# GNN with two layers: GpSimd normalises its tile of the first node stage from mean and rstd, without VectorE's shift

### What is the reference?

```python
def _layernorm(x, axis=-1, eps=1e-05):
    m = jnp.mean(x, axis=axis, keepdims=True)
    v = jnp.var(x, axis=axis, keepdims=True)
    return (x - m) / jnp.sqrt(v + eps)

# first layer, node side: agg is the segment sum of the edge messages
out_s = agg_s @ W_out_s + skip_s
out_v = jnp.einsum('nmi,mk->nki', agg_v, W_out_v) + skip_v
fs = jax.nn.silu(out_s[:, :64])
gate = jax.nn.sigmoid(out_s[:, 64:96])
gv = gate[:, :, None] * out_v
y = concatenate([fs, gv.reshape(N, -1)], axis=-1)

x = _layernorm(x + _L0_gnn_ref(x, ...), axis=-1)   # first edge stage, first node stage
x = _layernorm(x + _L1_gnn_ref(x, ...), axis=-1)   # second edge stage, second node stage
```

### Which lines change?

In the first node stage GpSimd's tile (row 3 of each group) is normalised as (y - mean) * rstd, in place of y * rstd + shift, and waits for rstd instead of the shift. VectorE therefore prepares three shifts for each group in place of four. The tile of mean and variance lives longer, so it has three buffers in place of two, and VectorE waits for GpSimd's last use before it writes one again. The second node stage does what it did, with the three buffers.

```diff
+MV_RING = 3
...
-        node_mv = [sb("node_mv%d" % b, [P, J, 2]) for b in range(2)]
+        node_mv = [sb("node_mv%d" % b, [P, J, 2]) for b in range(MV_RING)]
...
                 t = s.plus(-3)
                 if t.exists:
                     b, j = t.slot(2), J - 1
-                    wait_apart(pool, L.shift_ready, t.n + 1)
-                    gp.tensor_scalar(L.x[t.slot(RING)][:, j, 0:D], node_y[t.slot(Y_RING)][:, j, :], node_rstd[b][:, j:j + 1],
-                                     node_shift[b][:, j:j + 1], ALU.mult, ALU.add).then_inc(L.last_normed, 1)
+                    pool.wait_ge(L.rstd_ready, t.n + 1)
+                    gp.tensor_scalar(L.x[t.slot(RING)][:, j, 0:D], node_y[t.slot(Y_RING)][:, j, :], node_mv[t.slot(MV_RING)][:, j, 0:1],
+                                     node_rstd[b][:, j:j + 1], ALU.subtract, ALU.mult).then_inc(L.last_normed, 1)
...
         def dve_mean(dve, L, t):
 
-            b = t.slot(2)
-            if L.k == 1 and t.back(2):
-                wait_apart(dve, L.varp_ready, t.n - 1)
-            wait_apart(dve, L.stats_ready, t.n + 1)
+            if t.back(MV_RING):
+                if L.k == 1:
+                    dve.wait_ge(L.varp_ready, t.n - MV_RING + 1)
+                else:
+                    dve.wait_ge(L.last_normed, t.n - MV_RING + 1)
+            dve.wait_ge(L.stats_ready, t.n + 1)
             for j in range(J):
-                last = nc.vector.bn_aggr(node_mv[b][:, j, :], node_stats[:, j, :])
+                last = nc.vector.bn_aggr(node_mv[t.slot(MV_RING)][:, j, :], node_stats[:, j, :])
             last.then_inc(L.mv_ready, 1)
...
                     if t.back(2):
                         dve.wait_ge(L.norm_ready, t.n - 1)
                         dve.wait_ge(L.last_normed, t.n - 1)
-                    for j in range(J):
-                        last = v.tensor_scalar(node_shift[b][:, j:j + 1], node_mv[b][:, j, 0:1], node_rstd[b][:, j:j + 1], -1.0,
+                    for j in range(J - 1):
+                        last = v.tensor_scalar(node_shift[b][:, j:j + 1], node_mv[t.slot(MV_RING)][:, j, 0:1], node_rstd[b][:, j:j + 1], -1.0,
                                                ALU.mult, ALU.mult)
                     last.then_inc(L.shift_ready, 1)
```

More of the change, by code:

```diff
@@ L856, in turn @@
                         act.wait_ge(L.shift_ready, t.n - 1)
-                    f(node_less[b][:, :], node_mv[b][:, :, 0], ACT.Copy, scale=-1.0)
-                    f(node_varp[b][:, :], node_mv[b][:, :, 1], ACT.Identity, bias=eps[:, :]).then_inc(L.varp_ready, 1)
+                    f(node_less[b][:, :], node_mv[t.slot(MV_RING)][:, :, 0], ACT.Copy, scale=-1.0)
+                    f(node_varp[b][:, :], node_mv[t.slot(MV_RING)][:, :, 1], ACT.Identity, bias=eps[:, :]).then_inc(L.varp_ready, 1)
                 t = s
@@ L1098, in turn @@
                         dve.wait_ge(L.rstd_ready, t.n - 1)
-                    v.tensor_scalar(node_varp[b][:, :], node_mv[b][:, :, 1], EPS, None, ALU.add).then_inc(L.varp_ready, 1)
+                    v.tensor_scalar(node_varp[b][:, :], node_mv[t.slot(MV_RING)][:, :, 1], EPS, None, ALU.add).then_inc(L.varp_ready, 1)
             run_turns(dve, GROUPS, RING, 4, 3, turn)
```

### What does the profiler show before the change?

The page is one execution under the profiler, slowest core; times in us unless marked ns, Lnnn a source line. Parts: engine busy times, 40 slices in busy tenths (PEclk is TensorE's granted clock), DMA queues, the critical chain, the costliest instruction groups (busy, mean ns, idle before and its releaser), DMA issues. The chain is left out here.

```text
span 2736.5 us, 59958 instructions
## 1 busy us (share of the span) xinstructions
PE 2374.3 (87%) x17856; PEld 2248.5 (82%) x17856; DVE 2129.3 (78%) x9263; ACT 1711.6 (63%) x3891; POOL 2198.9 (80%) x2335
## 2 busy tenths in 40 slices
PE   5989999866638999999987888888885999999997
PEld 5889999866537999999987888887884888888886
DVE  5767788744316999999996666666662999999998
ACT  3444555422216999999984444444441999999998
POOL 7842777877767999999996888888885888988987
PEclk9999999988778999999998999999997999999999
DMA  9997787866968999999974544454446899999994
GB/s 359 412 414 254 179 219 221 210 151 123 277 145 263 353 351 350 350 350 352 351 268 88 76 73 73 73 76 73 72 68 190 285 320 316 320 317 316 317 321 168
DMA packets 301618, 649.41 MB, mean 237 GB/s; under 512 B 40560, under 2 KB 112240, under 8 KB 293104
## 3 DMA queue, kind: packets, MB, share of 16 engines
q1 hardware_dynamic: 224912, 576.91, 60.0%
q0 software_dynamic: 75264, 67.79, 17.5%
q10 hardware_dynamic: 1120, 0.88, 0.1%
HBM read 338.00 MB, written 307.42 MB: 236 GB/s over the span
## 5 line engine op out<-in xcount | busy, mean ns | idle before, releaser
L480 POOL DMA_INDIRECT sums<-arena,sidx x392 | 638.6, 1629 | 278.8 <-issue 188.4
L771 PE MATMUL wide<-w_skip_s,same 128*128 128x96 f32 (+1 forms) x3136 | 588.5, 269 | 49.2 <-DVE arena L1125 49.0
L772 PE MATMUL wide<-w_skip_v,same 128*128 128x96 f32 x3136 | 627.2, 282 | 0.0
L891 ACT ACTIVATE arena<-arena,node_shift,node_rstd 128x160 f32<-128x160 f32 x1372 | 603.2, 508 | 13.5 <-POOL node_shift L615 8.5
L771 PEld LDWEIGHTS wide<-w_skip_s,same 128*128 128x128 f32 x3136 | 484.5, 191 | 89.3 <-issue 88.8
L772 PEld LDWEIGHTS wide<-w_skip_v,same 128*128 128x128 f32 x3136 | 476.1, 192 | 0.0
L500 POOL TENSOR_TENSOR node_rstd<-node_varp,minus_half 128x4 f32<-128x4 f32 x392 | 398.0, 1015 | 82.4 <-ACT node_varp L858 50.8
L807 ACT ACTIVATE wx<-wide 128x896 f32<-128x896 f32 (+1 forms) x196 | 164.3, 838 | 389.3 <-PE wide L659 389.3
L876 ACT ACTIVATE same<-wide 128x1024 f32<-128x1024 f32 x392 | 393.8, 1005 | 11.6 <-PE wide L750 11.6
L1038 DVE BATCH_NORM_STATS2 node_stats<-arena 128x6 f32<-128x160 f32 x1568 | 389.5, 308 | 0.1
L749 PE MATMUL wide<-ident,arena 128*128 128x128 f32 x1568 | 364.4, 273 | 3.4 <-DMA arena<-in_x_rows 2.5
(11 more groups left out here) (114 smaller groups left out, 5303.9 us busy)
## 6 DMA issues: line engine op xcount, KB each, us to landing
sums<-zeros SPq DMA_DIRECT2D x32, 2376.0 KB, 22.6
arena<-sums SPq DMA_DIRECT2D x196, 384.0 KB, 5.8
sums<-zeros SPq DMA_DIRECT2D x88, 724.5 KB
arena<-in_x_rows SPq DMA_DIRECT2D x196, 322.0 KB, 5.4
x_rows<-arena SPq DMA_DIRECT2D x196, 322.0 KB, 4.7
arena<-x_rows SPq DMA_DIRECT2D x196, 322.0 KB, 4.5
arena<-sums SPq DMA_DIRECT2D x196, 322.0 KB, 4.9
out_rows<-arena SPq DMA_DIRECT2D x196, 320.0 KB, 3.6
```

The source lines that it names most:

```text
L480: gp.indirect_dma_start(L.sums, bass.IndirectOffsetOnAxis(ap=L.sidx[:, 4 * q + tile:4 * q + tile + 1], axis=0), L.acc[q % ACC_SLOTS][:, po ...
L771: mm(o[:, j, 0:so], xT[:, j * P:(j + 1) * P], ws[:, 0:so], start=not summed, stop=not summed)
L772: last = mm(o[:, j, so:so + V3], xT[:, (J + j) * P:(J + j + 1) * P], wv[:, :], start=not summed, stop=not summed or j % 2 == 1)
L891: last = f(res[:, j, :], y[:, j, :], ACT.Identity, bias=node_shift[b][:, j:j + 1], scale=node_rstd[b][:, j:j + 1])
```

### How long did it take before?

| | |
|---|---|
| time, median of 3 runs | 2740.9 us (2739.83 to 2741.15) |
| the profiled execution | 2738.34 us, span 2736.5 us |
| busy share of the span | PE 87%, DVE 78%, POOL 80%, ACT 63% |
| first node stage, 1000 to 1300 us | PE 300.00, DVE 300.00, POOL 286.10, ACT 274.28 us busy; DMA share 1.00, 351 GB/s |

### What was expected?

The prediction took VectorE and GpSimd, both at 3.02 us a group, to bound the first node stage. Of the removed shift's 22.5 us it expected 0 to 2 to show: 2740.0 us, between 2728 and 2745.

### What happened to the run time?

The kernel now needs 3.0% more time.

The changed kernel takes 2825.33 us, median of 4 runs (2814.7 to 2828.84), against 2740.95 us before: slower, ratio 1.0305 with a 95% interval of [1.029, 1.032]. The profiled execution took 2828.84 us, span 2827.0 us.

The account below looks back on a forecast made before the run.

Parts of the forecast that it names:

- GpSimd keeps its work, so the time stays: First node stage: GpSimd keeps power, addition, tile, as many waits and its 0.14 us pause, so groups stay at 3.02 us.
- the strongest way to a slower end: First node stage: GpSimd's tile with subtract first costs 0.05 us more, 9.8 us over 196 groups, 2750.7 us; slower 0.12.
- One shift less is worth 0 to 2 us, because VectorE then waits for GpSimd: First node stage: VectorE drops to 2.90 us a group, then waits for GpSimd at 3.02; 0 to 2 us show.
- The 22.5 us of the shift: First node stage: one of VectorE's four shifts, 0.115 us, over 196 groups; showing in full, it would give 2718 us.
- VectorE and GpSimd have the same pace, and neither carries the other: First node stage: both engines pass a group every 3.02 us, each at that pace without following the other.
- the phase between the two engines: First node stage: GpSimd's tile starts 0.24 us before VectorE's variance instruction early, 0.21 us after it late.
- about full as well: First node stage: TensorE busy 300.00 of 300 us and DMA share 1.00.
- Edges and the second node stage do not move: Outside the first node stage: the kernel's edges and second node stage should keep their times.

### Why was the prediction wrong?

**The main cause.** The change gave GpSimd's tile, the normalising of row 3, a subtract. That made the tile 904 ns long in place of 476, on the engine whose turn sets the pace of the first node stage. The turn went from 3.02 to 3.46 us, and the tile's 0.429 us more, 196 times, is 84.1 us of the 84.4 us measured. It is shown from both sides. The kernel before took 2738.99 us on the chip of these runs; with only its pair of operations changed to subtract and multiply it took 2819.47 us, and the tile 909 ns. The changed kernel with multiply and add in place of subtract and multiply took 2737.15 us, and the tile 477 ns. It is the subtract and not the order: multiply and subtract took 904 ns, add and multiply 476 ns.

**GpSimd keeps its work, so the time stays: the step that failed.** The prediction took the tile's 0.48 us over to the new pair of operations without a reason, and it named a dearer tile only as the strongest way to a slower end, at 0.05 us a turn (2750.7 us). The way was right, the size was not: it was 0.43 us. The 0.05 us had no row behind it. The second node stage of the kernel before has GpSimd rows of the same instruction with other operations, and they warn that its price hangs on them (duration in ns as min/median/max, first and last start in us, forms):

```profile
L556 POOL TENSOR_SCALAR angle_turns<-angle_turns x25: 270/306/318, 2110.0 to 2706.4; 128x32 f32<-128x32 f32 x24, 128x16 f32<-128x16 f32 x1
```
```profile
L553 POOL TENSOR_SCALAR angle_turns<-angle_raw x25: 203/218/219, 2109.7 to 2704.8; 128x32 f32<-128x32 f32 x24, 128x16 f32<-128x16 f32 x1
```
```profile
L560 POOL TENSOR_SCALAR angle_part<-angle_turns x75: 252/289/301, 2110.4 to 2707.6; 128x32 f32<-128x32 f32 x72, 128x16 f32<-128x16 f32 x3
```

The first is a subtract alone, the second a multiply and an add, the third a multiply alone, all with fixed numbers as scalars and on the same 32 columns. The subtract alone took 88 ns more than the pair of multiply and add. Worked out per column that is 2.75 ns, and for 160 columns 440 ns, an estimate that comes within 12 ns of the 428 ns that the tile gained. That is luck: the multiply alone took 71 ns more than the same pair, by the same working 355 ns for 160 columns, and yet a multiply made no tile slow. So the rows do not give a rule, but a spread of 88 ns on a fifth of the tile's columns says that 0.05 us was not the most to fear.

**One shift less is worth 0 to 2 us, because VectorE then waits for GpSimd: right in what comes of it.** With the whole change in place except for the pair of operations the kernel was the same as before (ratio 0.9992, [0.9981, 1.0002]). The 22.5 us of the shift do not show. What the prediction had wrong is where VectorE started from: it waited for GpSimd already before the change.

**VectorE and GpSimd have the same pace, and neither carries the other: wrong.** GpSimd carries VectorE. The prediction read two things as proof of the opposite: VectorE has no idle time, and the phase between the two engines differs by 0.45 us early and late in the stage while both keep 3.02 us a turn. But VectorE's variance instruction (it adds eps to the four variances of a group), 155 ns at the least and 257 ns in the median of the stage, was partly a wait. With 0.10 us of wait in a turn of 3.02 us, VectorE's own turn was about 2.92 us, an estimate from these two lengths. Early, its end at 953.86 us falls on the end of GpSimd's tile (953.36 + 0.48 = 953.84). Late, it falls on the end of GpSimd's addition:

```profile
1380.97 1.44 POOL L515 TENSOR_TENSOR arena<-arena 128x640 f32<-128x640 f32 x1
...
1382.18 0.26 DVE L1099 TENSOR_SCALAR node_varp<-node_mv 128x4 f32<-128x4 f32 x1
```

1380.97 + 1.44 is 1382.41, and 1382.18 + 0.26 is 1382.44. Over the whole stage 192 of the 196 variance instructions end within 0.05 us of the end of a GpSimd instruction, 59 of them on a tile and 133 on an addition, and the other four took 0.15 to 0.17 us. The phases were two places at which VectorE locks on to GpSimd, not two free runners. When GpSimd's tile was cut to 80 columns, 64 ns shorter, with VectorE's work untouched, the time fell by 14 us (ratio 0.9948, [0.9932, 0.9965]), the turn going from 3.02 to about 2.96 us. TensorE and the DMA engines, which the prediction called about full as well, followed: 2638 matmuls in place of 2587 and 357 in place of 351 GB/s in the same 300 us. When a shift was taken from VectorE at the old pair of operations, the variance instruction grew from 255 to 378 ns and took up all that was saved. In the changed kernel it grew to 818 ns, again with its end on the end of a GpSimd instruction in 192 of 196 turns, and with its four columns written one by one the wait left it: 143 ns each, and idle time with GpSimd's addition as the releaser in its place.

The Trainium skill, page "SBUF — State Buffer", section "Who interferes with whom", says that a VectorE instruction in a 2-port mode and a GpSimd instruction exclude each other, the second waiting until the first has finished. The Trainium skill, page "VectorE: DVE Perf Modes", section "What auto-detection actually checks", adds that the engine takes such a mode when a single source and the destination are in SBUF and their outermost dimensions longer than one are both even or equal. The traces fit both: the form with 4 columns ends with GpSimd's instruction, and the forms with 1 column (191 ns for a shift, 143 ns for a variance), which have no dimension longer than one on a partition, run beside GpSimd's addition. That it is this port and no other resource is taken from the pages; the runs show only which form waits, and for whom.

**Edges and the second node stage do not move: right.** From the first to the last of GpSimd's tiles in the first node stage the profiled execution before took 584.4 us (853.7 to 1438.1) and the one after 669.9 us (856.0 to 1525.9), 85.5 us more of the 90.5 us between the two spans. The 5 us left lie 2.3 us ahead of the first tile and 2.7 us behind the last, less than the 14 us by which the runs of the changed kernel differ among themselves.

### What carries over to other kernels?

Before a rewrite that is the same on paper is given to an engine that sets the pace, price the very pair of operations there: look for any row of that engine with the same operation, and let the rows' spread, not a guess, size the risk. An engine at 100% busy need not be the one that sets the pace; compare an instruction's median with its shortest, and look whether its ends fall on the ends of another engine's instructions. Work taken off an engine that waits in this hidden way is only turned into a longer wait. And as add and multiply took 476 ns here, adding a negated mean would be the form of this tile to try; no run here did, it needs the negated mean from somewhere, and the shift that it saves was worth nothing that could be measured.

### What did the hardware show that I had not expected?

- GpSimd's instruction with two operations and two scalars from SBUF, on 128x160 f32, took 476 ns as multiply and add and as add and multiply, and 904 to 909 ns with a subtract in first or second place. Where the 428 ns come from was not tried; only one width was run with the subtract in a pair, so what it costs at another width is open.
- The same instruction with multiply and add took 412 ns at 80 columns and 476 ns at 160, 0.8 ns a column, so that most of it does not depend on the width.
- VectorE's instruction on 4 columns took from 159 to 1026 ns in the changed kernel, counted as busy throughout, and ended with a GpSimd instruction in 192 of 196 turns; written as four instructions on 1 column each, they took 143 ns each.
